# First keys as one plain product under the first layer norm, weights fetched in another order, and more products of ones

## The chip, the cores and the metric

The kernel runs on the 8 cores of one Trainium2 chip. The metric is the device time of the slowest core, in microseconds (us). All eight cores run the same program: the batch of 2 is split over two groups of four cores, and each core owns 64 of the 256 rows of one batch element. Nothing is exchanged between cores.

## The reference, cut to what matters

Eight residual blocks follow each other, each behind a layer norm. The change touches blocks 0 to 3:

```
x = x + quantised_matmul(layernorm(x), ctx)           # block 0
x = x + gated_ffn(layernorm(x), gate_w, up_w, down_w) # block 1: 1376 inner columns
x = x + attention(layernorm(x), ctx, Wq, Wk, Wv, Wo)  # block 2: 32 heads, 4 heads of keys
x = x + experts(layernorm(x), gate_w, expert_w)       # block 3: 8 experts, the best 2 chosen
```

Block 0 rounds its two factors to 8-bit numbers with zero points, so its product needs row sums of x and column sums of ctx beside the main product. In block 2 the keys are `[ctx, layernorm(x)] @ Wk`: the 512 rows of ctx are known from the start, the 256 rows of x only after block 1. Behind them come another attention, a feed-forward block with 4-bit weights, a cross attention and a router.

## The kernel before, in words

The program is a list of steps, one list for each block (`start_steps`, `ffn_steps`, `attention1_steps`, ...). Every engine walks the same list in the same order and does its own part of each step; semaphores with counted values order the engines. So a step's place in the list sets where its work stands in the queue of every engine, SyncE's DMA queue too.

Most products are made of three. A 32-bit operand is split into `hi` (rounded to the matmul's fast 32-bit form, by ScalarE) and `lo` (the rest, by VectorE), and `mm3` (lines 748 to 750) multiplies hi by hi, lo by hi and hi by lo. `low_last` (lines 766 and 770) takes the products that need no `lo` of one operand first. Some later steps use one plain 32-bit product for each tile instead.

- Block 0 (`start_steps`): VectorE normalises and rounds x, TensorE turns it (line 810), and ScalarE scales ctx, which VectorE rounds in four pieces (`quantise`). The step `sums` multiplies the pieces with ones (line 819, into `cz`, line 1400) and takes row sums (line 824, into `row_bias`, lines 1402 and 1403). VectorE raises the first tile of X by both (line 1406). ScalarE and then GpSimd do it for the second tile (lines 1172 and 1690). `qmm` (line 831) adds the main product to X.
- The first weights of block 1, `FIRST`, are in slot A. Their `lo` is made by GpSimd (line 1657), because `piece` gives it that whole load.
- Block 1 (`ffn_steps`): TensorE turns both tiles of the normalised x (`xnT`, line 810). ScalarE writes `H_hi` and VectorE `H_lo`. Then eleven tiles follow: `GU` i makes gate and up, `D` i the down product. The weights of GU alternate between slots A and B. Each slot is refilled by a DMA that waits until its `lo` is made (line 704, semaphore `lo_A` or `lo_B`). ScalarE's step `context` copies ctx, turned, into `H_hi` (line 1176); `lows` makes the low parts later. Just ahead of the last `D` stands `K 0 0`, the first head of keys over the 512 rows of ctx.
- Block 2 (`attention1_steps`): 64 units of scores, softmax and values, with the other keys placed beside them: `K 1 0` at unit 1 and `K 1 1` at unit 4.
- `warm` issues bf16 products of ones with ones whose result nobody reads. Before, it stands at three late layer norms and at one softmax (`WARMING`).

Of the kernel before, what the change touches and what calls it, by code (L numbers as in the profile page):

```python
# [90 lines left out]
WARMING = {"xT6": 12, "ct": 5, "xT7": 12, "rt": 8}  # L91
# [28 lines left out]
def piece(step):  # L120

    _, load, i, n = step
    size = width_of(load) // n

    share = 1 if load == FIRST else POOL_SHARE.get(array_of(load), 0)
    return i * size, i * size + int(size * share), i * size + size
# [18 lines left out]
def adds(step):  # L145
# [21 lines left out]
    if k == "QN":  # L167
        return {"g_full": 1, "g_done": 1, "q_ln": 1, "rq": 1}
    if k in ("V", "PV", "q"):
        return {"g_full": 1, "g_done": 1, "hi": 1}  # L170
# [73 lines left out]
def start_steps():  # L244
    return [("start",), *followed(0, [[]] * TT), ("scale",), *[("xqT", tt) for tt in range(TT)], ("quantise",),
            *loaded("A", "w_gu", 0), ("sums",), *followed(1, [[("qmm", tt)] for tt in range(TT)]),
            ("W", ("dn0", "w_dn", 0)), ("W", ("B", "w_gu", 1))]


def ffn_steps():  # L250
# [6 lines left out]
    out = [("begin",), *turned(1), *split(("dn0", "w_dn", 0)), *split(("B", "w_gu", 1)), ("context",), ("GU", 0), ("IL", 0), *gu(2), *dn(1), ("W", ("C", "w_k2", 0))]  # L257
# [11 lines left out]
    return out + [("K", 0, 0), ("D", IT - 1), *followed(2, [[("Yadd", tt)] for tt in range(TT)])]  # L269


def attention1_steps():
# [23 lines left out]
    beside = {0: [("V", CT + 1, 0)], 1: [("K", 1, 0)], 4: [("K", 1, 1)]}  # L296
# [140 lines left out]
def build_program(nc, ins, out, blocks=8):  # L437
    ctx = ExitStack()
    with ctx:
# [227 lines left out]
        def _(sp):  # L667
            c = Counts()

            def do(step, block):  # L670
# [5 lines left out]
                elif k == "context":  # L676
# [66 lines left out]
        def _(pe):  # L743
# [54 lines left out]
            def do(step, block):  # L798
                k = step[0]
                if k in ("xnT", "xqT", "xT"):  # L800
                    tt = 0 if k == "xT" else step[1]
                    if block == 0 and tt == 0:
                        pe.wait_ge(sem("const"), 1)
                    t = bank_t()
                    if k == "xT" and block > 5:
# [9 lines left out]
                elif k == "sums":  # L815

                    for kt in range(CT):
                        pe.wait_ge(sem("cq"), kt + 1)
                        m = nc.tensor.matmul(Y[0], ones_bf[:, :], ctx_q[:, kt, :], start=kt == 0, stop=kt == CT - 1)
                    m.then_inc(sem("csum"), 1)  # L820
                    pe.wait_ge(sem("t_done"), c.at("t_done"))
                    for tt in range(TT):
                        for kt in range(KT):
                            m = nc.tensor.matmul(Y[2][:, 2 * tt:2 * tt + 2], xq_T[:, kt, tt * P:tt * P + P],
                                                 ones_bf[:, 0:2], start=kt == 0, stop=kt == KT - 1)
                    m.then_inc(sem("rowsum"), 1)
# [6 lines left out]
                elif k == "GU":  # L833

                    i = step[1]
                    w_ = weights("AB"[i % 2])
                    inner_hi[0] = c.at("hi", 1)
                    g = bank_g()
                    if i == 0:
                        pe.wait_ge(sem("hi"), c.at("hi"))  # L840
                        for which in range(2):
                            group = [(over(w_, lambda t: t[:, kt * 2 * P + which * P:kt * 2 * P + which * P + P]), over(H, lambda h: h[:, kt, SC:KV]))
# [43 lines left out]
                elif k == "K":  # L886
# [3 lines left out]
                    if g_ == 0:  # L890
                        pe.wait_ge(sem("ctx_lo"), KT) if n == 0 else pe.wait_ge(sem("t_done"), c.at("t_done"))
# [6 lines left out]
                    m.then_inc(sem("g_full"), 1)  # L898
                elif k == "KT":
# [44 lines left out]
                elif k == "S":  # L944
                    u = step[1]
                    if block == 2:
                        r = u % 8
                        kv = u // (8 * GROUPS // KV_HEADS[2])
                        pe.wait_ge(sem("g_done"), max(keys_done[kv], queries_done[r // 4]))
                        at = (r // 2 % 2) * SQ + (r % 2) * P  # L950
# [199 lines left out]
        def _(act):  # L1150
# [3 lines left out]
            def do(step, block):  # L1154
# [151 lines left out]
        def _(dve):  # L1306
# [21 lines left out]
            def do(step, block):  # L1328
# [69 lines left out]
                elif k == "sums":  # L1398
                    dve.wait_ge(sem("csum"), 1)
                    ts(cz[:, :], Y[0], derived[:, 6:7], None, ALU.mult).then_inc(sem("cz"), 1)  # L1400
# [398 lines left out]
```

## Time and profile before

| | |
|---|---|
| Time, three runs | 700.9 us median (700.64 to 701.49) |
| Profiled execution, its own time | 701.52 us |
| Its span (slowest core, core 2) | 699.7 us |
| Spans of the eight cores | 686.7 to 699.7 us |
| TensorE busy | 656.3 us, 94% of the span |
| TensorE's clock, 40 slices | full but for one slice of 17.5 us, the second, at 7 tenths |
| VectorE, ScalarE, GpSimd busy | 64%, 49%, 17% of the span |

The span runs from the first to the last instruction of a core. The own time is what the device took for that execution, 1.8 us more. All rows of a timeline or a chain are of core 2. "PEclk" is the clock that TensorE was granted: 1.00 is 2.4 GHz and 0.50 is 1.2 GHz. Before the first change of the clock in a core's record it reads 1.00 whatever it was.

### The profile page before, as it was taken

The numbers are of one execution on the slowest core, as the hardware profiler recorded it, in microseconds if no ns is written. First come the engines' busy times: TensorE is split into PE (matmuls) and PEld (weight loads), VectorE is DVE, ScalarE is ACT, GpSimd is POOL, SyncE is SP. The second block draws the span as 40 slices with busy tenths as digits, with TensorE's granted clock in tenths as the row PEclk, the third lists the DMA queues.
The fourth block names the chain that finished last, engine by engine and source line by source line (L and its number), as shares of the span: only waits on it lengthen the run. The fifth ranks groups of instructions, "written<-read, shape, count | busy, mean of one in ns | idle before, by whom it ended". The sixth has DMA issues, their size and how long they took to land.

```text
span 699.7 us, 10149 instructions; the slowest of 8 cores (686.7 to 699.7 us)
## 1 busy us (share of the span) xinstructions
PE 656.3 (94%) x3818; PEld 555.2 (79%) x3818; DVE 447.2 (64%) x828; ACT 340.7 (49%) x746; POOL 121.5 (17%) x123
## 2 busy tenths in 40 slices
PE   2799899999999999999999899998998999999896
PEld 1599688988888988898887688886987889868653
DVE  5677647686776687668685768424455438778523
ACT  3456436566665566556564344434566447411101
POOL 2200001122222122212221000001331235600000
PEclk9799999999999999999999999999999999999999
DMA  7456500211111111111103343117133446497900
GB/s 226 151 181 185 207 1 16 106 61 60 61 61 61 61 61 60 62 60 61 61 1 121 115 169 138 60 52 249 61 121 121 181 129 233 133 334 233 254 26 8
DMA packets 15632, 79.49 MB, mean 114 GB/s; under 512 B 2336, under 2 KB 2592, under 8 KB 8544
## 3 DMA queue, kind: packets, MB, share of 16 engines
q1 hardware_dynamic: 15584, 78.84, 33.7%
q8 instruction: 31, 0.51, 0.3%
q14 instruction: 17, 0.14, 0.1%
HBM read 78.70 MB, written 0.13 MB: 113 GB/s over the span
## 4 chain that ended last, share of the span: by engine, by line
PE 72%; DVE 13%; DMA 6%; issue 5%; ACT 3%; POOL 0%; SPq 0%; POOLq 0%; ACTq 0%; DVEq 0%
PE banks L748 16%; PE banks L750 16%; PE banks L749 16%; PE banks L976 7%; PE banks L766 5%; PE banks L934 3%; PE banks L770 3%; DMA scale<-in_scale_w 2%; DMA raw_C<-in_w_k 1%; PE banks L1007 1%; DVE w_A_lo L1458 1%; DMA raw_B<-in_w_v 1%; DVE w_B_lo L1458 1%; PE banks L1074 1%; ACT w_B_hi L1195 1%
## 5 line engine op out<-in xcount | busy, mean ns | idle before, releaser
L1703 POOL TENSOR_SCALAR prob<-prob,rinv 128x768 f32<-128x768 f32 x80 | 72.5, 909 | 347.8 <-DVE rinv L1492 347.8
L1277 ACT ACTIVATE PT_hi<-banks 128x384 fp32r<-128x384 f32 x160 | 69.8, 490 | 53.2 <-PE banks L976 53.0
L1322 DVE TENSOR_TENSOR PT_lo<-banks,PT_hi 128x384 fp32r<-128x384 f32 x160 | 81.1, 549 | 0.7 <-ACT PT_hi L1277 0.7
L976 PE MATMUL banks<-ident,prob 128*128 128x128 f32 x480 | 66.6, 274 | 5.2 <-DVE PT_lo L1322 4.6
L976 PEld LDWEIGHTS banks<-ident,prob 128*128 128x128 f32 x480 | 53.9, 140 | 9.5 <-issue 5.8
L1480 DVE TENSOR_REDUCE nbias<-banks 128x1 f32<-128x768 f32 x64 | 60.1, 940 | 0.0
L1270 ACT ACTIVATE prob<-banks,nbias 128x768 f32<-128x768 f32 x64 | 58.0, 906 | 3.7 <-DVE nbias L1480 2.9
L748 PE MATMUL banks<-KX_hi,QX_hi 128*128 128x512 f32 (+1 forms) x160 | 56.0, 350 | 0.0
L749 PE MATMUL banks<-KX_lo,QX_hi 128*128 128x512 f32 (+1 forms) x160 | 54.3, 340 | 0.0
L750 PE MATMUL banks<-KX_hi,QX_lo 128*128 128x512 f32 (+1 forms) x160 | 54.3, 339 | 0.0
L748 PE MATMUL banks<-PT_hi,VX_hi 128*128 128x512 f32 (+1 forms) x144 | 53.2, 369 | 0.0
L750 PE MATMUL banks<-PT_hi,VX_lo 128*128 128x512 f32 (+1 forms) x144 | 51.1, 355 | 0.0
L749 PE MATMUL banks<-PT_lo,VX_hi 128*128 128x512 f32 (+1 forms) x144 | 51.0, 354 | 0.0
L1195 ACT ACTIVATE w_B_hi<-raw_B 128x512 fp32r<-128x512 f32 (+2 forms) x58 | 47.6, 836 | 4.6 <-PE banks L750 3.5
L748 PE MATMUL banks<-H_hi,w_A_hi 128*128 128x256 f32 x168 | 48.4, 288 | 0.1
L750 PE MATMUL banks<-H_hi,w_A_lo 128*128 128x256 f32 x168 | 47.3, 281 | 0.0
L749 PE MATMUL banks<-H_lo,w_A_hi 128*128 128x256 f32 x168 | 47.1, 280 | 0.0
L1685 POOL TENSOR_TENSOR rstd<-var,neg_half 128x1 f32<-128x1 f32 x13 | 8.3, 638 | 211.9 <-DVE var L1357 211.9
L1458 DVE TENSOR_TENSOR w_B_lo<-raw_B,w_B_hi 128x512 fp32r<-128x512 f32 (+2 forms) x46 | 39.8, 871 | 5.6 <-ACT w_B_hi L1195 5.4
L1458 DVE TENSOR_TENSOR w_A_lo<-raw_A,w_A_hi 128x512 fp32r<-128x512 f32 (+2 forms) x46 | 39.8, 872 | 4.6 <-ACT w_A_hi L1195 4.6
L1195 ACT ACTIVATE w_A_hi<-raw_A 128x512 fp32r<-128x512 f32 (+2 forms) x47 | 36.4, 783 | 10.5 <-PE banks L770 7.5
L1322 DVE TENSOR_TENSOR OX_lo<-banks,OX_hi 128x512 fp32r<-128x512 f32 x16 | 11.1, 692 | 43.0 <-ACT OX_hi L1282 43.0
(289 smaller groups left out, 1607.9 us busy)
## 6 DMA issues: line engine op xcount, KB each, us to landing
raw_B<-in_w_o SPq DMA_DIRECT2D x15, 1024.0 KB, 4.9
raw_A<-in_w_q SPq DMA_DIRECT2D x12, 1024.0 KB, 4.9
scale<-in_scale_w SPq DMA_DIRECT2D x6, 1024.0 KB, 13.1
raw_A<-in_w_ex SPq DMA_DIRECT2D x4, 1024.0 KB, 5.8
raw_B<-in_w_ex SPq DMA_DIRECT2D x4, 1024.0 KB, 5.9
raw_A<-in_w_gu SPq DMA_DIRECT2D x6, 512.0 KB, 3.9
raw_C<-in_w_k SPq DMA_DIRECT2D x3, 1024.0 KB, 7.8
raw_Q<-in_w_q SPq DMA_DIRECT2D x3, 1024.0 KB, 8.0
```

Of the source, the lines that this page charges most:

```text
L748: nc.tensor.matmul(o, a[0], b[0], start=start, stop=False)
L749: nc.tensor.matmul(o, a[0], b[1], start=False, stop=False)
L750: return nc.tensor.matmul(o, a[1], b[0], start=False, stop=stop)
L766: nc.tensor.matmul(o, a[p], b[q], start=i + j == 0, stop=False)
L976: m = nc.tensor.transpose(t[:, m_ * P:m_ * P + P], probs(block, u)[:, kk:kk + P], ident[:, :])
L1195: copy(w[slot][0][:, at:end], raw[slot][:, at:end], ACT.Copy).then_inc(sem("hi_" + slot), 1)
L1270: copy(probs(block, u)[:, :], S[u % 2], ACT.Exp, bias=nbias[:, u % 4:u % 4 + 1], scale=scale, accum_out=rsum[:, u % 4:u % 4 + 1]).then_inc ...
L1277: copy(turned_probs(block, u, 0, half), src, ACT.Copy).then_inc(sem("hi"), 1)
L1322: tt_(dst, src, f32(hi_), ALU.subtract).then_inc(sem(done), 1)
L1458: tt_(w[slot][1][:, at:end], raw[slot][:, at:end], f32(w[slot][0][:, at:end]), ALU.subtract)\
L1480: nc.vector.reduce_max(nbias[:, u % 4:u % 4 + 1], S[u % 2], AX.X, negate=True).then_inc(sem("bias"), 1)
L1703: nc.gpsimd.tensor_scalar(p[:, :], p[:, :], rinv[:, u % 4:u % 4 + 1], 1.0, ALU.mult, ALU.mult)\
```

## The change

Seven edits:

1. **First keys** (`Kp`, `KE`). The 12 split products of `K 0 0` are gone. Instead 4 plain 32-bit products of the raw weights with the raw turned ctx stand behind `qmm`, ahead of the turning of x; they write bank 3 and wait for the DMAs of ctxT and of slot C. ScalarE and VectorE split the result into `KX_hi` and `KX_lo` in block 1. `K 1 0` moves to the place of `K 0 0`, and `K 1 1` from unit 4 to unit 1.
2. **Fetches.** SyncE issues ctxT, two small arrays and slot C (1 MB) right behind ctx, ahead of the weights of slots A, dn0 and B.
3. **First `lo` of slot A.** VectorE makes it, in two halves (`LW`) ahead of and behind the two splits of x; GpSimd makes it no longer. ScalarE makes its `hi` behind `qmm`.
4. **`sums`.** The row sums stand between the second and the third column sum, and VectorE makes `row_bias` before `cz`.
5. **GpSimd's shift** of the second tile also waits for VectorE's instruction on the first (`lifted`).
6. **Products of ones:** 18 ahead of the first turning of x, 3 ahead of the second, one behind each of three column sums, and 8 ahead of the first turning at the experts.
7. TensorE's first step now also waits for the semaphore `folds` of GpSimd.

```
-WARMING = {"xT6": 12, "ct": 5, "xT7": 12, "rt": 8}
+WARMING = {"x0": 18, "x1": 3, "sums": 1, "layer1": 0, "layer3": 8, "xT6": 12, "ct": 5, "xT7": 12, "rt": 8}
...
-            *loaded("A", "w_gu", 0), ("sums",), *followed(1, [[("qmm", tt)] for tt in range(TT)]),
-            ("W", ("dn0", "w_dn", 0)), ("W", ("B", "w_gu", 1))]
+            ("fetch",), ("W", ("C", "w_k2", 0)), ("W", FIRST), ("sums",), *followed(1, [[("qmm", tt)] for tt in range(TT)]),
+            ("W", ("dn0", "w_dn", 0)), ("W", ("B", "w_gu", 1)), ("HI", FIRST, 0, 1), ("Kp",)]
...
-    out = [("begin",), *turned(1), *split(("dn0", "w_dn", 0)), *split(("B", "w_gu", 1)), ("context",), ("GU", 0), ("IL", 0), *gu(2), *dn(1), ("W", ("C", "w_k2", 0))]
+    out = [("begin",), ("LW", 0), *turned(1), ("LW", 1), ("KE",), *split(("dn0", "w_dn", 0)), *split(("B", "w_gu", 1)), ("context",), ("GU", 0), ("IL", 0), *gu(2), *dn(1)]
...
-    return out + [("K", 0, 0), ("D", IT - 1), *followed(2, [[("Yadd", tt)] for tt in range(TT)])]
+    return out + [("K", 1, 0), ("D", IT - 1), *followed(2, [[("Yadd", tt)] for tt in range(TT)])]
...
-    beside = {0: [("V", CT + 1, 0)], 1: [("K", 1, 0)], 4: [("K", 1, 1)]}
+    beside = {0: [("V", CT + 1, 0)], 1: [("K", 1, 1)]}
...
                     if k == "xqT":
+                        warm(Y[1], WARMING["x" + str(tt)])
+                    if k == "xnT" and block == 3 and tt == 0:
+                        warm(t, WARMING["layer3"])
...
+                elif k == "Kp":
+                    pe.wait_ge(sem("dma_ctxT"), 16)
+                    pe.wait_ge(sem("dma_C"), 16)
+                    for kt in range(KT):
+                        m = nc.tensor.matmul(Y[3], raw["C"][:, kt * D:kt * D + HD], ctxT_raw[:, kt, :], start=kt == 0, stop=kt == KT - 1)
+                    m.then_inc(sem("first_keys"), 1)
+                    warm(Y[1], WARMING["layer1"])
...
+                elif k == "KE":
+                    act.wait_ge(sem("first_keys"), 1)
+                    copy(KX[0][0][:, 0:SC], Y[3], ACT.Copy).then_inc(sem("hi"), 1)
...
+                elif k == "LW":
+                    hi_, lo_, src = (t[:, 0:SLOT // 2].rearrange("p (k w n) -> p k w n", k=KT, w=2)[:, :, step[1], :] for t in (*w["A"], raw["A"]))
+                    dve.wait_ge(sem("hi_A"), 1)
+                    tt_(lo_, src, f32(hi_), ALU.subtract).then_inc(sem("lo_A"), 1)
+                elif k == "KE":
+                    split_lo(KX[0][1][:, 0:SC], Y[3], KX[0][0][:, 0:SC], "keys_split")
...
                     pool.wait_ge(sem("cz"), 1)
+                    pool.wait_ge(sem("lifted"), 1)
```

**TensorE, from the start of the program to the turning of x in block 1.** Of before (behind the first wait; a row is one instruction or several alike, and the bracket holds its waits):

```order
L810 MATMUL banks<-ident,xn 128x128 [waits xn,t_done,const]
L810 MATMUL banks<-ident,xn 128x128 x3
L810 MATMUL banks<-ident,xn 128x128 [waits xn,t_done]
L810 MATMUL banks<-ident,xn 128x128 x3
L819 MATMUL banks<-ctx_q,ones_bf 128x512 [waits cq] x4
L824 MATMUL banks<-ones_bf,xq_T 128x2 [waits t_done]
L824 MATMUL banks<-ones_bf,xq_T 128x2 x7
L831 MATMUL banks<-ctx_q,xq_T 128x512 [waits g_done]
L831 MATMUL banks<-ctx_q,xq_T 128x512 x3
L831 MATMUL banks<-ctx_q,xq_T 128x512 [waits g_done]
L831 MATMUL banks<-ctx_q,xq_T 128x512 x3
L810 MATMUL banks<-ident,xn 128x128 [waits xn,t_done]
```

and of the changed kernel, where line 795 is `warm`, 821 the turning, 837 the column sums and 921 the plain product, with the row sums at 833 and `qmm` at 845:

```order
L833 MATMUL banks<-ones_bf,xq_T 128x2 [waits t_done]
L833 MATMUL banks<-ones_bf,xq_T 128x2 x7
L837 MATMUL banks<-ctx_q,ones_bf 128x512 [waits cq]
L795 MATMUL banks<-ones_bf 128x512
L837 MATMUL banks<-ctx_q,ones_bf 128x512 [waits cq]
L845 MATMUL banks<-ctx_q,xq_T 128x512 [waits g_done]
L845 MATMUL banks<-ctx_q,xq_T 128x512 x3
L845 MATMUL banks<-ctx_q,xq_T 128x512 [waits g_done]
L845 MATMUL banks<-ctx_q,xq_T 128x512 x3
L921 MATMUL banks<-ctxT_raw,raw_C 128x512 [waits dma_C,dma_ctxT]
L921 MATMUL banks<-ctxT_raw,raw_C 128x512 x3
L821 MATMUL banks<-ident,xn 128x128 [waits xn,t_done]
```

The row sums stand two column sums earlier, and the four plain products stand between `qmm` and the turning, with the waits for two DMAs.

**VectorE, from the rounded ctx to the weights of block 1.** Of before:

```order
L1400 TENSOR_SCALAR cz<-banks,derived 128x512 [waits csum]
L1402 TENSOR_SCALAR row_bias<-banks,derived 128x2 [waits rowsum]
L1403 TENSOR_SCALAR row_bias<-row_bias,derived 128x2 [waits dve]
L1406 SCALAR_TENSOR_TENSOR X<-X,row_bias,cz 128x512 [waits cz,row_bias]
L1412 SCALAR_TENSOR_TENSOR X<-banks,derived,X 128x512 [waits g_full,dve]
```

and further on, behind the second tile's statistics:

```order
L1357 TENSOR_SCALAR var<-mean_var 128x1 [waits dve]
L1373 TENSOR_SCALAR xn<-X,mean_var,rstd 128x512 [waits rstd] x2
L1322 TENSOR_TENSOR H_lo<-banks,H_hi 128x4x128 [waits hi] x2
L1458 TENSOR_TENSOR w_dn_lo<-raw_dn,w_dn_hi 128x512 [waits hi_dn0]
L1458 TENSOR_TENSOR w_B_lo<-raw_B,w_B_hi 128x1024 [waits hi_B]
```

and of the changed kernel:

```order
L1430 TENSOR_SCALAR row_bias<-banks,derived 128x2 [waits rowsum]
L1431 TENSOR_SCALAR row_bias<-row_bias,derived 128x2 [waits dve]
L1433 TENSOR_SCALAR cz<-banks,derived 128x512 [waits csum]
L1436 SCALAR_TENSOR_TENSOR X<-X,row_bias,cz 128x512 [waits cz,row_bias]
L1443 SCALAR_TENSOR_TENSOR X<-banks,derived,X 128x512 [waits g_full,lifted]
```

and further on:

```order
L1387 TENSOR_SCALAR var<-mean_var 128x1 [waits dve]
L1403 TENSOR_SCALAR xn<-X,mean_var,rstd 128x512 [waits rstd] x2
L1472 TENSOR_TENSOR w_A_lo<-raw_A,w_A_hi 128x4x128 [waits hi_A]
L1352 TENSOR_TENSOR H_lo<-banks,H_hi 128x4x128 [waits hi] x2
L1472 TENSOR_TENSOR w_A_lo<-raw_A,w_A_hi 128x4x128 [waits hi_A]
L1352 TENSOR_TENSOR KX_lo<-banks,KX_hi 128x512 [waits hi]
L1496 TENSOR_TENSOR w_dn_lo<-raw_dn,w_dn_hi 128x512 [waits hi_dn0]
L1496 TENSOR_TENSOR w_B_lo<-raw_B,w_B_hi 128x1024 [waits hi_B]
```

`row_bias` stands ahead of `cz`. Behind the layer norm three instructions are new, all ahead of `w_B_lo`, which `GU` 1 waits for: the two halves of `w_A_lo` and `KX_lo`.

## Rows read from the trace of the kernel before

**Rows 1.** The page: engines' busy time, share and count of instructions

```profile
PE 656.3 (94%) x3818; PEld 555.2 (79%) x3818; DVE 447.2 (64%) x828; ACT 340.7 (49%) x746; POOL 121.5 (17%) x123
```

**Rows 2.** Span and mean granted clock of each core

```profile
core 0: 686.7 us, clock 0.989
core 1: 699.0 us, clock 0.984
core 2: 699.7 us, clock 0.982
```

**Rows 3.** Windows of core 2: us, busy (x) by engine, PEclk, DMA share, GB/s

```profile
20.00:24.00 4.00, 0.15 (x1) 0.18 (x2) 3.50 (x9) 0.00 (x0) 2.05 (x3) 0.82 0.60 185
...
30.00:32.00 2.00, 2.00 (x12) 2.00 (x11) 0.00 (x0) 0.10 (x1) 0.00 (x0) 0.50 0.68 207
...
36.50:75.00 38.50, 38.50 (x274) 36.09 (x273) 27.30 (x43) 23.87 (x40) 0.00 (x0) 1.00 0.65 204
100.00:300.00 200.00, 198.81 (x1217) 176.14 (x1217) 144.29 (x275) 121.42 (x255) 40.92 (x45) 1.00 0.17 59
```

**Rows 4.** Chain that ended last, core 2, first part: start us, us, what

```profile
16.17 0.62 PE banks L819
...
17.79 0.95 DVE row_bias L1403
...
18.77 0.76 DVE X L1406
...
23.85 2.10 PE banks L810 x8
```

**Rows 5.** Timeline of core 2 in the start: start us, us, engine, line, operation

```profile
16.36 2.35 POOL L1657 TENSOR_TENSOR w_A_lo<-raw_A,w_A_hi 128x1024 fp32r<-128x1024 f32 x1 [6.29 <-ACT w_A_hi L1195]
...
16.83 3.00 PE L831 MATMUL banks<-ctx_q,xq_T 128*128 128x512 bf16 x8
```

**Rows 6.** Timeline of core 2 under the first layer norm

```profile
24.15 0.55 DVE L1373 TENSOR_SCALAR xn<-X,mean_var,rstd 128x512 f32<-128x512 f32 x1 [0.44 <-POOL rstd L1685]
...
26.67 0.69 DVE L1322 TENSOR_TENSOR H_lo<-banks,H_hi 128x512 fp32r<-128x512 f32 x1 [0.30 <-ACT H_hi L1210]
...
26.71 0.55 PE L766 MATMUL banks<-H_hi,w_A_hi 128*128 128x256 f32 x1 [0.78 <-ACT H_hi L1210]
...
28.06 1.23 DVE L1458 TENSOR_TENSOR w_B_lo<-raw_B,w_B_hi 128x1024 fp32r<-128x1024 f32 x1
...
31.97 0.41 PE L748 MATMUL banks<-H_hi,w_B_hi 128*128 128x256 f32 x1
```

**Rows 7.** DMA issues of core 2's first 80 us, KB each, us to landing

```profile
raw_A<-in_w_gu SPq DMA_DIRECT2D x6, 512.0 KB, 3.9
...
ctxT_raw<-in_ctxT SPq DMA_DIRECT2D x1, 1024.0 KB, 13.5
```

**Rows 8.** Timeline of core 2: the second keys' first product, and the next step

```profile
112.61 0.48 PE L748 MATMUL banks<-H_hi,w_C_hi 128*128 128x512 f32 x1
...
115.50 0.39 PE L748 MATMUL banks<-KX_hi,QX_hi 128*128 128x512 f32 x1
```

**Rows 9.** Timeline of TensorE, core 2: plain products, and the next piece

```profile
613.92 3.70 PE L1017 MATMUL banks<-raw_B,OXP 128*128 128x512 f32 x8 [2.37 <-DVE OXP L1524]
617.46 0.82 PE L976 MATMUL banks<-ident,prob 128*128 128x128 f32 x6
```

**Rows 10.** Timeline of TensorE, core 2: twelve products of ones

```profile
670.18 2.75 PE L791 MATMUL banks<-ones_bf 128*128 128x512 bf16 x12
```

**Rows 11.** Timeline of core 2 ahead of the experts

```profile
384.98 0.63 PE L770 MATMUL banks<-w_B_hi,OX_lo 128*128 128x512 f32 x2
...
387.43 0.63 PE L810 MATMUL banks<-ident,xn 128*128 128x128 f32 x4 [1.82 <-DVE xn L1373]
```

**Rows 12.** Windows of core 2 at the first expert, columns as in rows 3

```profile
391.00:392.00 1.00, 1.00 (x5) 0.76 (x4) 0.66 (x3) 1.00 (x2) 0.00 (x0) 0.58 0.00 0
...
394.00:396.00 2.00, 2.00 (x14) 1.81 (x13) 0.00 (x0) 0.00 (x0) 0.00 (x0) 0.85 0.22 29
```

More of the change, by code:

```diff
@@ L123, in piece @@
     size = width_of(load) // n
-    share = 1 if load == FIRST else POOL_SHARE.get(array_of(load), 0)
+    share = POOL_SHARE.get(array_of(load), 0)
     return i * size, i * size + int(size * share), i * size + size
@@ L168, in adds @@
         return {"g_full": 1, "g_done": 1, "q_ln": 1, "rq": 1}
+    if k == "KE":
+        return {"hi": 1}
+    if k == "LW":
+        return {"lo_A": 1}
     if k in ("V", "PV", "q"):
@@ L817, in do @@
                     for kt in range(CT):
+                        if kt == CT - 2:
+                            pe.wait_ge(sem("t_done"), c.at("t_done"))
+                            for tt in range(TT):
+                                for i in range(KT):
+                                    m = nc.tensor.matmul(Y[2][:, 2 * tt:2 * tt + 2], xq_T[:, i, tt * P:tt * P + P],
+                                                         ones_bf[:, 0:2], start=i == 0, stop=i == KT - 1)
+                            m.then_inc(sem("rowsum"), 1)
                         pe.wait_ge(sem("cq"), kt + 1)
                         m = nc.tensor.matmul(Y[0], ones_bf[:, :], ctx_q[:, kt, :], start=kt == 0, stop=kt == CT - 1)
+                        if kt < CT - 1:
+                            warm(Y[1], WARMING["sums"])
                     m.then_inc(sem("csum"), 1)
[L821 to L826, printed above, removed]
                 elif k == "qmm":
@@ L835, in do @@
                     i = step[1]
-                    w_ = weights("AB"[i % 2])
+                    w_ = weights("AB"[i % 2]) if i else w["A"]
                     inner_hi[0] = c.at("hi", 1)
@@ L841, in do @@
                         for which in range(2):
+                            pe.wait_ge(sem("lo_A"), which + 1)
                             group = [(over(w_, lambda t: t[:, kt * 2 * P + which * P:kt * 2 * P + which * P + P]), over(H, lambda h: h[:, kt, SC:KV]))
@@ L1403, in do @@
                     ts(row_bias[:, :], row_bias[:, :], derived[:, 4:5], None, ALU.mult).then_inc(sem("row_bias"), 1)
+                    dve.wait_ge(sem("csum"), 1)
+                    ts(cz[:, :], Y[0], derived[:, 6:7], None, ALU.mult).then_inc(sem("cz"), 1)
                     dve.wait_ge(sem("row_bias"), 1)
                     dve.wait_ge(sem("cz"), 1)
-                    chain(stt(X[:, 0, :], X[:, 0, :], row_bias[:, 0:1], cz[:, :], ALU.add, ALU.add))
+                    stt(X[:, 0, :], X[:, 0, :], row_bias[:, 0:1], cz[:, :], ALU.add, ALU.add).then_inc(sem("lifted"), 1)
+                    dve.wait_ge(sem("lifted"), 1)
                 elif k == "qmm":
```

14 lines of the change are left out of this document (9 added, 5 removed).

## The prediction

> **What bounds the kernel now.** I read the page first. TensorE is busy for 656.3 of the 699.7 us [rows 1], and that share is an average, so the windows come next. From 36.5 to 75 us (block 1) TensorE has no idle time at all, and from 100 to 300 us (block 2) it is busy 198.81 of 200 us at full clock [rows 3]. In both stretches a product less is its time less, and nothing on VectorE or ScalarE is worth anything by itself. It is otherwise in the first 33 us. There the chain of work runs through VectorE: the last column sum at 16.17, a tiny `row_bias` of 0.95 us at 17.79, the raised X at 18.77, the turning of x at 23.85 [rows 4]. TensorE is busy 0.15 us between 20 and 24 us [rows 3]. Its clock falls in that stretch (0.82 on average, from 1.00 to 0.50), is at 0.50 (1.2 GHz) from 30 to 32 us, and is back at 1.00 in the next row, from 36.5 us [rows 3]. So the 24 products of `GU` 0, from 26.71 to the first of `GU` 1 at 31.97 [rows 6], run at half pace, 5.26 us. A last look goes to the cores: core 2 is the slowest, core 1 is 0.7 us behind it, and core 0 is 13 us shorter [rows 2]. A gain must reach cores 1 and 2 both.
>
> **Part by part, on core 2.**
>
> *The start.* From the last column sum to the raised X pass 2.60 us: a product of 0.62, `cz` of about 0.75, and `row_bias`, whose second instruction takes 0.95 us for 2 columns [rows 4]. GpSimd's `w_A_lo` runs from 16.36 for 2.35 us, to 18.71 [rows 5], and `row_bias` ends at 18.74. The changed kernel has `row_bias` ahead of `cz` and no GpSimd work there, so 1.38 us should be left, a gain of 1.2 us. Lower bound 0.8: each column sum now has a product of ones of 0.43 us (low clock) behind it, and the row sums stand in the row, which can make the last one late by 0.4 us. GpSimd's shift now starts behind the raised X, some 0.7 us later than it could. It ends well ahead of its reader, which also stands behind a statistics step, so I cost it at nothing; uncovered it would cost those 0.7 us.
>
> The Trainium skill has a rule for the long `row_bias`: in "SBUF — State Buffer", section "Who interferes with whom", VectorE and GpSimd share a port pair that one of them holds for a whole instruction. The two ends, 18.71 and 18.74, agree with it. By it the first half of `w_A_lo`, now a VectorE instruction with two SBUF inputs, could also be held up by GpSimd's split of the gate weights. Without the rule `row_bias` would be 0.95 us long in its new place too, but under the wait for the column sum; the gain would be about the same.
>
> *The plain keys.* Eight plain 32-bit products take 613.92 to 617.46, 0.44 us each [rows 9]; four are 1.8 us, or 3.5 at the low clock. `qmm` starts at 16.83 and takes 3.00 us [rows 5], so they run from 19.8 to 21.6. The turning would start at 23.85 less 1.2, at 22.65, so they are covered. At the low clock they end at 23.3 and push it by 0.7 us, half the lower end below. They need ctxT and slot C. Before, ctxT was issued at 4.41, landed 13.5 us later [rows 7] and was the last of 3.75 MB; now slot C is the last of 3.5 MB, so I expect it at 16 to 18 us, ahead of 19.8. Slot A's first `hi` (4.0 MB) is needed at 23.5, the `hi` of slot B at 26.
>
> *Turning and `GU` 0.* The turning starts 1.2 us earlier. Four turned tiles take 0.63 us at the high clock [rows 11] and eight with their wait 2.10 at the low one [rows 4]; I take 0.4 for that, so `GU` 0 starts at 26.71 less 1.6, 25.1. At the high clock it needs half of 5.26, 2.6 us, and ends at 27.7. Now VectorE is late: behind the second xn (24.15 and 0.55, so 24.7, now 23.5) it has six instructions of about 0.69 us, that of `H_lo` (two halves of `w_A_lo`, two `H_lo`, `KX_lo`, `w_dn_lo`), and 1.23 us of `w_B_lo` [rows 6]. That is 5.4 us, to 28.9. So `GU` 1 starts at 28.9 instead of 31.97, and its own first products at the low clock are gone (0.4, an estimate: it is low at 32 us, so some six products of 0.22 us halve). Upper end: 3.5 us gained. Lower end: the clock is low all through `GU` 0, which then ends at 25.5 + 5.26 = 30.7; 1.3 us gained. Which of them depends on whether the clock stays up between the plain keys (21.6) and 25.1, where only eight turned tiles run; before, it fell in a stretch of 4 us with nothing [rows 3]. I expect it to fall on some of the slow cores and take 2.5, the middle.
>
> The refill of slot A waits for its `lo`, and is issued at about 26 instead of 18.7. It takes 3.9 us [rows 7] and lands at 30; its `hi` can't start before the first `inner_hi`, about 30.6. So it is covered by 0.6 us. `w_A_lo` then ends at about 33.0, when TensorE ends `D` 0. This is a tie; it may cost 0 to 0.5.
>
> *The keys.* `K 1 0` in block 2 takes from 112.61 to 115.50 [rows 8]; its place at the end of block 1 was held by 12 alike. One set of 12 is gone, in stretches where TensorE never waits: 2.8 us (a 0.1 us gap belongs to the change of step). ScalarE and VectorE keep as many instructions. `K 1 1`, three units earlier, has the same neighbours and costs nothing. Bounds 2.6 to 2.9.
>
> *The experts.* TensorE ends at 385.6 and waits to 387.43 [rows 11]. Twelve products of ones take 2.75 us [rows 10], eight 1.83: they fill the gap exactly, and may delay the turning by 0.1. The low clock comes later: it falls inside 391 to 392 and is back inside 394 to 395 [rows 12]. What stands ahead of the fall are products of 8 columns and turned tiles, and these stay. About 3.4 us at half pace cost 1.6. I take a gain of 0.3; bounds 1.6 gained, and 1.6 lost where the eight run at the low clock (3.4 us).
>
> The Trainium skill's "TensorE: Matmul & The Clock Gate", section "Why this matters for your kernels", advises against idle gaps between bursts of products. By it alone the eight would keep the clock up, and the sum would be lower by 1.3. The row of 391 us shows a fall with TensorE busy 1.00 of 1.00 us [rows 12], which speaks against so simple a use.
>
> The 18 and 3 products ahead of x fill waiting. They start behind `folds` (2.4 us); at low clock all 18 end by 10.1, and the first x comes at 11.1 on core 2. Cost nothing.
>
> **Sum:** 2.5 + 2.8 + 0.3 = 5.6 us. The profiled execution took 701.52; 695.9 remain. It lies 0.6 above the median of the runs, 700.9, so I predict **695.3**. About 1.4 us (0.2%) can be told from no change.
>
> **Rivals.**
>
> *A, the clock stays up*, in `GU` 0 and at the experts on both slow cores: 3.5 + 2.8 + 1.6 = 7.9, 693.0 us. For it: TensorE is nearly always busy from 13 us on. Against: the eight turned tiles alone between 21.6 and 25.1. The page on the clock gate named above would make this the plain outcome.
>
> *B, the products of ones do nothing:* the clock is low through `GU` 0. 1.4 + 2.8 + 0 = 4.2, 696.7 us. For it: a stretch as thin as the one in which the clock fell before.
>
> *C, given back later.* Slow cores have stretches at low clock in blocks 4 to 7, and core 2 is 13 us behind core 0 at the end [rows 2] though their clocks differ by 0.007. Work that moves by 6 us meets the clock and other cores' transfers elsewhere: one or two more stretches of 1.6 us give 697 to 698.5.
>
> *D, slower than before.* The plain products wait for slot C ahead of both turnings in TensorE's queue, and all of block 1 is behind these. They may end at 22.65 free of charge, so C must land by 20.9. Each microsecond later is one lost. The gain of 5.6 is used up at 26.5, and 1.4 us slower means a landing at 27.9, 11 us behind what rows 7 suggest: 702.5 us or more.
>
> **How the numbers follow.** Forecast 0.50 (its own range 694 to 696.2); A 0.17; B 0.18; C 0.11; D 0.04. D alone is slower; of C a small part reaches 699.5, so same is 0.03. The range goes from A's to C's end, 692.6 to 698.3; it leaves out D, the tail of C and deeper gains, about 0.15 together.
>
> **What would show it.** Right: no 12 products of 512 columns at block 2's unit 1, four of 0.44 us ending ahead of the turning; `row_bias` under 0.3 us; `GU` 1 starting at 29 to 31 behind `w_B_lo` or `GU` 0; block 2 shorter by 2.8 us on every core. Wrong: the turning waiting for the plain products; a wait for `w_A_lo` in each tile of block 1; a slowest core whose lead at 100 us is gone by 660.

## The result and the profile after

The changed kernel takes **693.73 us** (median of 7 runs, 691.93 to 707.17), the kernel before 700.64 (7 runs beside them). The ratio is 0.9901, with a 95% interval of 0.9876 to 0.9926: 6.9 us less, where 5.6 were forecast and 695.3 us predicted. In some executions a few cores run at a lower clock and the time is longer (707.17 us here); the ratios leave these out. The profiled execution took 695.71 us, 5.8 less than that of before.

Two cores of the profiled execution (span and mean granted clock, as in [rows 2]):

```profile
core 1: 693.9 us, clock 0.989
core 2: 680.0 us, clock 1.000
```

The slowest core is now core 1, and core 2, the slowest of before, is 14 us ahead of it. So the sum of a stage's gains must not be read off one core of each execution. I compare stages on all eight cores instead. A mark is the start of one instruction of VectorE or TensorE in a timeline, counted from the core's first statistics instruction on x, and the table has the mean over the cores, in us. Single rows below are of core 1, set beside core 2 of before (the slowest of each):

| Stage | before | after | difference |
|---|---|---|---|
| x arrived to first X raised | 11.53 | 10.74 | -0.8 |
| to the turning of x in block 1 | 16.61 | 15.84 | -0.8 |
| to the first product of `GU` 0 | 19.47 | 18.68 | -0.8 |
| to the first gated tile | 25.31 | 22.52 | -2.8 |
| to the second gated tile | 28.97 | 27.36 | -1.6 |
| to the end of block 1 (first `Yadd`) | 74.44 | 72.99 | -1.45 |
| `Yadd` to the first normalised x of block 3 | 303.89 | 301.81 | -2.1 |
| from there to the experts' weights | 12.51 | 11.14 | -1.4 |
| to block 4's `qvar` | 81.94 | 81.58 | -0.4 |
| from there to the router | 208.85 | 207.04 | -1.8 |

The table shows a gain that is won and partly lost again: 2.8 us at the first gated tile, of which 1.2 are gone one tile later. (A gated tile is what VectorE makes of one `GU`.) The rows add up to 7.1 us, as the spans of all eight cores shrink by 7.1 us in the mean; that of the slowest shrinks by 5.8.

VectorE of core 1 in the start (start us, us, engine, line, operation; compare [rows 4]):

```profile
16.13 0.28 DVE L1430 TENSOR_SCALAR row_bias<-banks,derived 128x2 f32<-128x2 f32 x1
16.44 0.23 DVE L1431 TENSOR_SCALAR row_bias<-row_bias,derived 128x2 f32<-128x2 f32 x1
16.89 0.75 DVE L1433 TENSOR_SCALAR cz<-banks,derived 128x512 f32<-128x512 f32 x1 [0.22 <-PE banks L837]
17.75 0.75 DVE L1436 SCALAR_TENSOR_TENSOR X<-X,row_bias,cz 128x512 f32<-128x512 f32 x1
```

The second instruction of `row_bias` takes 0.23 us instead of 0.95 [rows 4], and from the last column sum (16.47) to the raised X pass 1.28 us instead of 2.60. But core 2 of before, with its 0.95, was the exception. The other seven cores of that execution had 0.55 us there and 2.21 us in all; core 1:

```profile
16.25 2.50 POOL L1657 TENSOR_TENSOR w_A_lo<-raw_A,w_A_hi 128x1024 fp32r<-128x1024 f32 x1 [5.74 <-ACT w_A_hi L1195]
...
18.23 0.55 DVE L1403 TENSOR_SCALAR row_bias<-row_bias,derived 128x2 f32<-128x2 f32 x1
```

GpSimd's instruction ends at 18.75 and `row_bias` at 18.78. The two ends lie within 0.04 us of each other on all eight cores.

TensorE of the same core from the column sum to `GU` 1:

```profile
16.47 0.38 PE L837 MATMUL banks<-ctx_q,ones_bf 128*128 128x512 bf16 x1
16.69 1.89 PE L845 MATMUL banks<-ctx_q,xq_T 128*128 128x512 bf16 x8
18.86 3.67 PE L921 MATMUL banks<-ctxT_raw,raw_C 128*128 128x512 f32 x8 [0.28 <-DMA raw_C<-in_w_k]
22.84 0.63 PE L821 MATMUL banks<-ident,xn 128*128 128x128 f32 x4 [0.31 <-DVE xn L1403]
23.83 0.63 PE L821 MATMUL banks<-ident,xn 128*128 128x128 f32 x4 [0.36 <-DVE xn L1403]
25.68 0.36 PE L770 MATMUL banks<-H_hi,w_A_hi 128*128 128x256 f32 x1 [1.22 <-ACT KX_hi L1253]
...
28.87 0.38 PE L752 MATMUL banks<-H_hi,w_B_hi 128*128 128x256 f32 x1
```

Three things are to be seen. The four plain products take 3.67 us (18.86 to 22.53), and the profile has two records for each, "x8". Only 0.31 us of waiting for `xn` is left behind them (0.05 to 0.84 us on the eight cores). They began only when slot C had landed, at 18.73 us. `GU` 0 waits last for ScalarE's `KX_hi` of line 1253, the split of the new keys. And from 25.68 to 28.87 it takes 3.19 us instead of 5.26 [rows 6].

The clock of core 1 (windows: us, busy (count) of PE, PEld, DVE, ACT, POOL, then PEclk, DMA share, GB/s; compare [rows 3]):

```profile
12.00:16.00 4.00, 3.34 (x19) 1.69 (x18) 3.80 (x11) 2.64 (x5) 0.00 (x0) 0.59 0.87 247
17.00:21.00 4.00, 3.71 (x13) 1.55 (x12) 3.75 (x7) 0.67 (x2) 1.76 (x2) 1.00 0.87 316
20.00:24.00 4.00, 3.34 (x12) 1.39 (x11) 3.39 (x10) 1.55 (x2) 1.93 (x4) 1.00 0.18 74
30.00:32.00 2.00, 2.00 (x18) 2.00 (x17) 0.43 (x2) 0.75 (x2) 0.00 (x0) 1.00 0.67 128
```

From 20 to 24 us TensorE is busy for 3.34 us instead of 0.15, and the clock is 1.00 from 17 us on, at 2.4 GHz, where before it fell to 0.50 in this stretch and was still there at 30 to 32 us [rows 3]. It holds through `GU` 0 on all eight cores of this execution: from its first product to the first gated tile pass 3.84 us on each, where before it was 5.45 to 6.01.

What takes 1.2 us back at the second tile, on core 1 (issue on SyncE's queue, ScalarE's `hi`, VectorE's `lo`):

```profile
26.51 0.33 SPq L708 DMA_DIRECT2D raw_A<-in_w_gu  x1
31.67 1.06 ACT L1222 ACTIVATE w_A_hi<-raw_A 128x1024 fp32r<-128x1024 f32 x1 [1.21 <-DMA raw_A<-in_w_gu]
32.76 1.23 DVE L1496 TENSOR_TENSOR w_A_lo<-raw_A,w_A_hi 128x1024 fp32r<-128x1024 f32 x1 [1.85 <-ACT w_A_hi L1222]
```

and TensorE's waits of this core, 20 to 80 us:

```profile
PE banks L770 <- ACT KX_hi L1253: 1.2, 1, 1.2
...
PE banks L752 <- DVE w_A_lo L1496: 0.7, 1, 0.7
```

The refill of slot A is issued only at 26.51, behind both halves of `LW`, and lands 5.1 us later. ScalarE stands waiting for it, with its part of the second gated tile (`silu`) behind, and `GU` 2 waits 0.7 us for the `lo` (0.55 in the mean, up to 0.9, and not at all on core 0).

### The profile page after: what moved, and what is told of

It is laid out like the page before. It is cut to its first block, busy times and chain, and to the rows that moved or that the text cites. A ratio compares the mean times of both kernels' runs of the same rounds, so it can differ in the third digit from the quotient of the medians.

```text
span 693.9 us, 10206 instructions; the slowest of 8 cores (680.0 to 693.9 us)
## 1 busy us (share of the span) xinstructions
PE 659.6 (95%) x3846; PEld 552.8 (80%) x3846; DVE 447.1 (64%) x830; ACT 340.2 (49%) x746; POOL 119.0 (17%) x122
## 4 chain that ended last, share of the span: by engine, by line
PE 69%; DVE 12%; DMA 8%; issue 5%; ACT 3%; POOL 2%; SPq 0%; POOLq 0%; ACTq 0%; DVEq 0%
PE banks L752 16%; PE banks L754 15%; PE banks L753 15%; PE banks L1003 6%; PE banks L770 5%; PE banks L959 3%; PE banks L774 2%; DMA scale<-in_scale_w 2%; DMA raw_C<-in_w_k 2%; DMA pk<-in_packed_w 1%; DVE w_A_lo L1496 1%; PE banks L1034 1%; DVE PT_lo L1352 1%; DVE w_B_lo L1496 1%; DMA raw_B<-in_w_v 1%
```

## The experiments

Twelve runs. The first four were made on one chip beside 17 runs of the kernel before (699.8 us), the next four on another beside 35 (699.0); the changed kernel was not run there. Beside the last four, on a third chip, the kernel before took 713.7 us. Their times tell little, and only their stages up to the experts are read. Stages are means over the eight cores, as in the table above.

**The changed kernel again**, as the measure for the others.

> The changed kernel again, as the partner of the runs beside it. Ratio to before 0.990, so 6.9 us less. In its profile: the first product of block 1's third tile (GU 2) waits 0.7 to 1.1 us for the refill of slot A on most cores; the stage from the first xn to the experts' weights takes 10.2 or 11.7 us, where before it took 11.8 or 13.2.

693.93 us, ratio 0.9914 (0.989 to 0.9938). End of block 1 at 72.86 us, block 2 301.81, the experts' stage 10.95. In this execution `GU` 0 is not at full clock everywhere: from its first product to the first gated tile pass 3.84 us on six cores, but 5.15 on core 1 and 6.00 on core 7. The wait of `GU` 2 was expected to be 0.7 to 1.1 us on most cores. It is 0.52 in the mean: 1.07 and 0.65 on two cores, 1.78 on one, and zero on three.

**All new products of ones left out.**

```
-WARMING = {"x0": 18, "x1": 3, "sums": 1, "layer1": 0, "layer3": 8, ...
+WARMING = {"x0": 0, "x1": 0, "sums": 0, "layer1": 0, "layer3": 0, ...
```

> The changed kernel without the new products of ones, at the start and at the experts (nothing else differs). Theory 1, they hold up the clock: the column sums and qmm run at half pace, GU 0 runs at 0.21 us for a product instead of 0.12 on most cores, the experts' stage takes 11.8 or 13.2 us; 3 to 5 us slower than the changed kernel, ratio to before 0.995 to 0.997. Theory 2, the plain keys alone fill TensorE enough: GU 0 still at 0.12 us, less than 1.5 us lost, and that at the experts.

694.18 us, ratio 0.9907 (0.9878 to 0.9936), the same as with them. `GU` 0 runs at full clock on every core (3.84 us to the first gated tile, eight times), so it isn't the ones at the start that hold the clock there. What they do is seen ahead of it. Without them the last column sum runs at half pace on every core (0.61 us) and `qmm` takes 2.8 to 3.6 us (1.89 in the changed kernel on core 1), the plain keys start 1 us later, and the turning comes at 16.38 us instead of 15.86. The plain keys then end where the turning starts, with at most 0.07 us between them. With the ones this gap is up to 0.83 us.

The end of block 1 nevertheless comes earlier without them, at 72.26 us instead of 72.86. `GU` 2 waits on no core. The refill is issued 0.3 us later than with the ones (19.79 us from the first statistics, against 19.49), but lands in 3.6 us in the mean instead of 4.7. Core 1:

```profile
25.82 0.33 SPq L708 DMA_DIRECT2D raw_A<-in_w_gu  x1
...
29.57 1.04 ACT L1222 ACTIVATE w_A_hi<-raw_A 128x1024 fp32r<-128x1024 f32 x1
```

Why it lands sooner isn't shown. The experts' stage is 12.53 us instead of 10.95: there the ones do something. The total, which is the same, is made of both.

**The first keys as split products again.**

```
-    ... ("HI", FIRST, 0, 1), ("Kp",)]
+    ... ("HI", FIRST, 0, 1)]
-    return out + [("K", 1, 0), ("D", IT - 1), ...
+    return out + [("K", 0, 0), ("D", IT - 1), ...
-    beside = {0: [("V", CT + 1, 0)], 1: [("K", 1, 1)]}
+    beside = {0: [("V", CT + 1, 0)], 1: [("K", 1, 0)], 4: [("K", 1, 1)]}
```

> The changed kernel with the keys as before: 12 split products at the end of block 1, K 1 0 at unit 1 of block 2, no plain products under the layer norm; fetches and products of ones stay. Theory 1, TensorE bounds blocks 1 and 2: their time from the first down sum to the first xn of the experts is 2.8 us longer on every core. Beside that, with nothing on TensorE between qmm and the turning, the clock may fall there: GU 0 at 0.21 us and 1 to 2 us more. In all 3 to 5 us slower than the changed kernel. Rival, the 12 products were covered by VectorE or ScalarE in block 2: under 1 us.

The split of the result (`KE`) and the wait for it go with them. 696.53 us, ratio 0.9959 (0.9932 to 0.9986). Without the plain keys 2.6 us of the gain go, a little less than the 3 to 5 expected. Block 2 takes 303.90 us, as before the change, and 2.1 more than with them, where 2.8 were expected. And `GU` 0 is at half pace again, on all eight cores; on core 1 in these windows (columns as above):

```profile
18.00:21.00 3.00, 0.00 (x0) 0.00 (x0) 2.79 (x9) 1.06 (x1) 1.22 (x2) 0.87 0.47 186
21.00:24.00 3.00, 2.07 (x8) 1.43 (x8) 2.23 (x4) 0.93 (x2) 1.38 (x3) 0.50 0.00 0
24.00:27.00 3.00, 2.63 (x12) 2.66 (x13) 2.71 (x5) 3.00 (x6) 0.00 (x0) 0.50 0.16 38
```

TensorE does nothing from 18 to 21 us, the clock falls inside that stretch and stays at 0.50.

**Work of no use in the place of the plain keys.** Split keys as just above, but with 17 products of ones where the plain ones stood (3.83 us, on core 1 from 17.60 to 21.43).

```
+    pe.wait_ge(sem("dma_C"), 16)
+    warm(Y[1], 17)
```

> The changed kernel with the first keys as twelve split products again (as in the run before, which had nothing in the place of the plain products), but with 17 products of ones where the four plain products stood, the same 3.7 us of TensorE. Theory (any work of TensorE in that place holds the clock, so the plain keys are worth their 12 products and beside that the clock): the clock of all cores stays at 1.00 through GU 0, the first gated tile comes at about 22.5 us behind the arrival of x instead of 23.9, block 2 keeps its 303.9 us, and the kernel takes about 695.3 us, half of what the split keys cost. Rival (the earlier fall was chance, or it hangs on something else in the changed order): the clock falls at 21 to 24 us again and the time is that with the split keys, about 696.5.

695.17 us, ratio 0.9927 (0.9903 to 0.995). Core 1, the same windows:

```profile
18.00:21.00 3.00, 3.00 (x15) 1.36 (x14) 2.86 (x6) 1.06 (x1) 1.69 (x2) 1.00 0.46 175
21.00:24.00 3.00, 1.69 (x11) 0.84 (x8) 2.49 (x7) 0.92 (x2) 1.39 (x3) 1.00 0.00 0
24.00:27.00 3.00, 2.62 (x22) 2.65 (x23) 2.74 (x5) 3.00 (x6) 0.00 (x0) 1.00 0.12 19
```

`GU` 0 runs at full clock on all cores, and the first gated tile comes at 21.90 us instead of 23.93, the end of block 1 at 71.52 instead of 73.41. Block 2 keeps its 303.87 us. (The intervals of the two totals overlap; the stages don't.) So the two gifts of the plain keys are separate: work in that gap keeps the clock, of use or not, and the keys themselves take 2.1 us out of block 2. This kernel also shows the price of the new split: `GU` 0 starts at 18.06 us instead of 18.68, as nothing in its way waits for `KX_hi`.

**GpSimd's shift let go.** The wait for VectorE's instruction on the first tile (edit 5) taken out.

```
-                    pool.wait_ge(sem("lifted"), 1)
```

> The changed kernel, but GpSimd's shift of the second tile does not wait for VectorE's instruction on the first tile, as before the change. Theory (the shift is off the path, the wait costs and brings nothing): within 0.2% of the changed kernel, 693 to 695 us, the shift 0.7 us earlier. Rival (GpSimd's instruction beside VectorE's slows this one down, on the path): VectorE's raising of the first tile takes 1.5 to 2 us instead of 0.8, and everything behind it is 0.7 to 1.2 us later.

The rival is what the trace shows. VectorE and GpSimd of core 5:

```profile
17.42 1.85 DVE L1436 SCALAR_TENSOR_TENSOR X<-X,row_bias,cz 128x512 f32<-128x512 f32 x1
17.45 1.27 POOL L1728 TENSOR_TENSOR X<-X,cz 128x512 f32<-128x512 f32 x1 [7.42 <-DVE cz L1433]
```

Started together, GpSimd's instruction takes its usual 1.27 us, and VectorE's takes 1.85 instead of 0.75: it is 1.10 us longer, on all eight cores. The turning comes at 16.96 us instead of 15.84, and the gap between the plain keys and the turning grows to 1.0 to 1.9 us. The clock falls on the six cores with a gap of 1.7 to 1.9 us and not on the two with 1.0 and 1.4 (first gated tile at 24.82, end of block 1 at 74.48). The total is 695.14 us, ratio 0.9939 (0.9916 to 0.9963); the interval overlaps that of the changed kernel, the stages don't leave a doubt.

**The kernel before, with the first `lo` on VectorE.**

```
-    share = 1 if load == FIRST else POOL_SHARE.get(array_of(load), 0)
+    share = POOL_SHARE.get(array_of(load), 0)
```

> The kernel before, with one change: the low part of the first weights is made by VectorE, where its turn comes in the list, and not by GpSimd. Theory (GpSimd's long instruction held row_bias up): the second instruction of row_bias takes about 0.2 us instead of 0.95, and the first X is raised 0.7 us earlier counted from the last column sum. Rival (0.95 us is what so small an instruction costs at this place, and the changed kernel won it by order): it stays at 0.9 us. In VectorE's list the low part takes 1.2 us ahead of the column sums' reader or behind it, so the whole may gain nothing: 699 to 701 us.

VectorE of core 1:

```profile
16.05 1.22 DVE L1458 TENSOR_TENSOR w_A_lo<-raw_A,w_A_hi 128x1024 fp32r<-128x1024 f32 x1
17.19 0.74 DVE L1400 TENSOR_SCALAR cz<-banks,derived 128x512 f32<-128x512 f32 x1
17.85 0.27 DVE L1402 TENSOR_SCALAR row_bias<-banks,derived 128x2 f32<-128x2 f32 x1
18.16 0.23 DVE L1403 TENSOR_SCALAR row_bias<-row_bias,derived 128x2 f32<-128x2 f32 x1
...
18.42 0.75 DVE L1406 SCALAR_TENSOR_TENSOR X<-X,row_bias,cz 128x512 f32<-128x512 f32 x1
```

The same instruction in the same order takes 0.23 us on all eight cores when GpSimd has nothing to do, so GpSimd's long instruction had held it (by 0.3 us on seven cores, 0.7 on one). Nothing is won by that alone, 699.61 us, ratio 1.0003 (0.9979 to 1.0027), as the 1.22 us now stand in VectorE's own list (raised X at 11.50 us, before 11.53).

This run also shows what keeps GpSimd's shift away from VectorE's X in the old order. GpSimd is free here, and yet:

```profile
19.22 1.26 POOL L1690 TENSOR_TENSOR X<-X,cz 128x512 f32<-128x512 f32 x1 [9.11 <-ACT X L1172]
```

It waits for ScalarE's part of the second tile, and ScalarE for `row_bias`, which comes last in the old order. So the shift starts 0.80 us behind VectorE's instruction, on all eight cores, here as in the kernel before. In the new order `row_bias` comes first and ScalarE is done early. Nothing but edit 5 then keeps the two apart.

**The refill of slot A earlier.** Both halves of `LW` ahead of the turning, `KE` behind `dn(1)`.

```
-    out = [("begin",), ("LW", 0), *turned(1), ("LW", 1), ("KE",), ... *gu(2), *dn(1)]
+    out = [("begin",), ("LW", 0), ("LW", 1), *turned(1), ... *gu(2), *dn(1), ("KE",)]
```

> The changed kernel with both halves of w_A_lo ahead of the splits of x, and the split of the first keys behind the refilled weights of tile 2. Theory 1, the late refill and the wait for KX_hi each hold TensorE up once: GU 0 starts 0.5 us earlier, the refill is issued 1.4 us earlier, the wait ahead of GU 2 is gone, and the last down product of block 1 ends 1.0 to 1.5 us earlier on every core; ratio to before 0.988. Rival, H_lo comes 0.7 us later and GU 0 waits for it as long: under 0.4 us gained.

SyncE and ScalarE of core 1:

```profile
24.86 0.33 SPq L708 DMA_DIRECT2D raw_A<-in_w_gu  x1
...
29.77 1.04 ACT L1222 ACTIVATE w_A_hi<-raw_A 128x1024 fp32r<-128x1024 f32 x1
```

The `hi` has no DMA to wait for any more, on any core. The refill is issued 1.7 us earlier and lands in 3.7 us instead of 4.7. `GU` 0 starts at 18.09 us (18.66 in the changed kernel run beside it), `GU` 2 at 25.68 (27.26), and the end of block 1 comes at 71.81, 1.05 us ahead. The edit does two things, and this run doesn't tell their shares apart; the run without the ones gained 0.6 us by a refill that landed sooner, with `KE` in its old place. The total is 693.04 us, ratio 0.9912 (0.9882 to 0.9942), where 0.988 was expected; it doesn't tell it from the changed kernel.

**That once more, and beside it the same without the ones at the start.**

> The earlier kernel with the low part ahead of the splits and the split of the first keys later, timed again beside the changed kernel on one chip. Theory: 1 us less than the changed kernel in the same call, as the end of block 1 showed. Rival: no difference beyond 0.3 us.

> The changed kernel with both halves of the first weights' low part ahead of the two splits of x (so the refill of slot A is issued earlier), the split of the first keys behind the whole start of block 1, and without the ones at the start (18, 3 and 3). Theory (the wait of the third gate and up product for its refill and the wait of the first one for KX_hi are gone, and the ones there do nothing): the end of block 1 about 1 us earlier than in the changed kernel, total 692.9. Rival (the early gain is given back later): within 0.1% of the changed kernel, 693.2 to 694.6.

Both end block 1 at 71.94 us, the changed kernel beside them at 72.90: the 1 us is there again, and again without the ones. With these `GU` 0 is slow on two cores (5.14 and 5.15 us to the first gated tile), without them on none. The totals are of no use (707.80 and 706.14 us; the changed kernel 707.41, before 713.66), so it stays open whether the version is faster as a whole.

**The second keys back at unit 4.** Where are the 0.7 us that block 2 lacks of its 2.8?

```
-    beside = {0: [("V", CT + 1, 0)], 1: [("K", 1, 1)]}
+    beside = {0: [("V", CT + 1, 0)], 4: [("K", 1, 1)]}
```

> The changed kernel with the second half of the second keys (K 1 1, 12 products of 256 columns, 1.5 us) at unit 4, its place before the change, so that nothing stands at unit 1. The open question: 12 products of 512 columns, 2.8 us, are gone from block 2, but it is only 2.1 us shorter. Theory (keys at unit 1 fill TensorE's time while VectorE and ScalarE work on the softmax; the wait for PT_lo behind them has grown from 0.75 to 1.09 us): without any keys there that wait grows again, by 0.5 to 1.5 us, to about 1.6 to 2.6, and block 2 takes 302.3 to 303.3 us instead of 301.8. Rival (the place is free, as the prediction had it): the same wait within 0.1 us, and 301.8 us.

TensorE's first long wait in block 2, of before (core 2), of the changed kernel (core 2) and of this one (core 1):

```profile
119.16 0.92 PE L976 MATMUL banks<-ident,prob 128*128 128x128 f32 x6 [0.75 <-DVE PT_lo L1322]
```

```profile
113.79 0.92 PE L1003 MATMUL banks<-ident,prob 128*128 128x128 f32 x6 [1.09 <-DVE PT_lo L1352]
```

```profile
111.76 0.92 PE L1003 MATMUL banks<-ident,prob 128*128 128x128 f32 x6 [0.75 <-DVE PT_lo L1352]
...
114.96 0.92 PE L1003 MATMUL banks<-ident,prob 128*128 128x128 f32 x6 [1.23 <-DVE PT_lo L1352]
```

With nothing at unit 1 TensorE waits twice for the softmax, 0.75 and 1.23 us, and block 2 takes 302.55 us instead of 301.80. So keys placed there fill a wait. In the kernel before twelve products of 512 columns filled it, now twelve of 256, and the wait is 0.34 us longer; this is half of the missing 0.7 us. Another 0.14 us is a short stop of TensorE 7 us later (0.12 to 0.15 us on each core), which the kernel before doesn't have. The last 0.2 I haven't placed. The total, 708.86 us at a ratio of 1.0057 (0.9956 to 1.0159), says nothing.

**The eight ones at the experts left out.**

> The changed kernel without the eight products of ones ahead of the first turning at the experts. Theory (they shorten the low clock behind the layer norm): the stage from the last layer norm statistics to the experts' weights takes 12.5 us on average over the cores instead of 11.0, low clock for 3.4 to 7 us on every core instead of none to 3.4, and the kernel takes 1.4 us more, 695.3. Rival (what the clock gives there is given back later, as the kernel without any of the new ones suggests): the stage is longer by 1.5 us all the same, but the total is that of the changed kernel within 0.1%, 693.5 to 694.5.

The stage takes 12.58 us, 1.4 more than with them (11.14), and every core has a stretch of low clock there. The total is 694.45 us, inside the rival's 693.5 to 694.5, but its ratio of 0.9937 (0.9909 to 0.9964) is 0.0023 above the changed kernel's 0.9914, 1.6 us, as the theory has it. The intervals overlap, and the run without any new ones has 0.9907, so it can't be told whether the 1.4 us reach the end.

**The changed kernel once more, beside the last three.**

> The changed kernel once more, so that the three others are compared with it on one chip: ratio to the kernel before 0.990 to 0.992.

707.41 us, ratio 1.0025 (0.9902 to 1.0149), too wide to say anything of the 0.990 to 0.992 expected. Its stages up to block 3 are those of the other two executions (end of block 1 at 72.90 us, block 2 301.80, experts 10.55).

## Why the prediction was right or wrong

The time lies 1.6 us below the forecast, between it and rival A (693.0), and inside the range. Its steps did less well than its sum. The three terms of the forecast, 2.5 + 2.8 + 0.3, came out as 1.45, 2.1 and 1.4. Two were too high and one too low, and 0.4 and 1.8 us came from where nothing was forecast. That the sum is so near is in good part luck.

- **`row_bias` and the raised X: right, at the low end.** 1.28 us instead of 2.60 from the last column sum (1.38 forecast). The sum itself comes some 0.15 us later in the mean, behind a product of ones, in the direction of the lower bound. The mean over the cores is 0.8, for 1.2 forecast. The forecast was read from core 2, where the instruction took 0.95 us; on the other seven cores it took 0.55, and 2.21 us passed, not 2.60. That GpSimd held the instruction is now shown, not only read off two ends.
- **GpSimd's shift at no cost: right as put, but the step was looked at from the wrong side.** I asked what a later shift costs. The question was what the old order would cost here: 1.1 us on the path and, through the longer gap, the clock. Before the change ScalarE's part of the second tile, which waits for `row_bias`, held the shift back by 0.80 us and so kept the two apart. With `row_bias` ahead of `cz` (edit 4) that is gone, and edit 5 is what keeps edit 4 from losing as much as it wins. The Trainium skill's "SBUF — State Buffer", section "Who interferes with whom", says that a VectorE instruction with two SBUF inputs contends with a GpSimd instruction that reads SBUF. The trace agrees: X and `cz` both lie there, and 1.85 is 0.75 and 1.10. The prediction quotes that section for `row_bias` and for `w_A_lo`, and not for this pair.
- **The plain keys: the cost was mis-sized by a factor of two.** "0.44 each, four are 1.8 us" read eight records as eight products. They were four: line 1044 of the changed kernel, the same code as in [rows 9], runs over `h in range(4)`. A plain 32-bit product of 512 columns takes 0.92 us at full clock, four split ones' worth of 0.23. So the four took 3.67 us, and on core 1 0.31 us of the cover was left where I had 1.1. The conclusion (covered) held by luck: the clock was up from 17 us on, so `qmm` was done over a microsecond earlier than forecast (1.89 us instead of 3.00). At the low clock they would take 7.3 us and, from 18.86, end at 26.2, which would push the turning of 22.84 by 3.4 us (an estimate), not 0.7. Slot C landed at 17.2 to 18.9 us, on four cores later than the 16 to 18 expected, and three cores waited for it, 0.2 to 0.5 us. The Trainium skill's "FP8 and Floating Point Precision", section "TensorE Precision Notes", counts four passes for true FP32; 3.67 us for sixteen passes is 0.23 each, and the trace agrees.
- **The clock in `GU` 0: right that it could fall on some cores, too many of them counted.** It fell on none in the first execution. Over the seven executions that have the ones at the start and the plain keys and leave the shift in its place it fell on 13 of 56 cores (4.9 to 6.0 us from the first product of `GU` 0 to the first gated tile instead of 3.84), against 8 of 8 before. The middle, 1.0 us lost of 3.5, was too much. It hangs on the gap ahead: with nothing in it, it falls on 8 of 8; with the plain keys and 1.7 to 1.9 us of waiting behind them, on 6 of 6; with 1.0 and 1.4 us, on none of 2; with 17 ones, on none of 8. The error in the size of the plain keys is part of it: on core 1 they ended at 22.5, not 21.6, and only 0.3 us of waiting was left to the turning. The ones at the start, which I had costed at nothing, do nothing good for it: without them it fell on none of 16. There the plain keys run later, up to the turning, so that the two runs differ in the gap too. But the gap doesn't decide it alone, as of the 13 cores two had 0.1 us or less.
- **`GU` 0 at 25.1, `GU` 1 at 28.9: on core 1 the second right (28.87), the first 0.6 late (25.68).** `GU` 0 waits for ScalarE's count, which now includes `KX_hi`. I had listed `KX_lo` on VectorE and not `KX_hi` on ScalarE. There it cost nothing that lasts, since VectorE's list bound `GU` 1. In the mean of the cores `GU` 1 starts 2.7 us earlier than before, where 3.1 were forecast.
- **The refill of slot A: wrong.** "This is a tie; it may cost 0 to 0.5". It landed 4.9 us behind its issue in the mean, not 3.9, and the second gated tile lost 1.2 us again. Moved ahead together with `KE` behind, the end of block 1 comes 1.0 us earlier, three times; landed in 3.6 us in the old place, it comes 0.6 earlier. So the time of landing counts as much as that of the issue, and what sets it is open.
- **The keys in block 2: 2.1 us, not 2.8.** The place at the end of block 1 was neutral as forecast. The place at unit 1 was not: what stands there covers a wait for the softmax.
- **The experts: 1.4 us on the stage, for 0.3 forecast,** near the bound of 1.6. Here the eight ones do matter for the clock: of eight cores three have no low stretch after, and none without them. Whether it reaches the end isn't shown.

By stages the sum is then 1.45 for the start and block 1 (2.0 to 2.5 forecast), 2.1, 1.4 and 0.4, 5.3 us to the start of block 4. The last 1.8 us come from blocks 4 to 7, which the change doesn't touch, and their cause is open. What can be said is how unsteady that part is. It takes 204 to 213 us on the eight cores of one execution. On core 1 after the change TensorE waits there as follows (460 to 694 us):

```profile
PE banks L1044 <- DVE OXP L1562: 4.0, 1, 4.0
PE banks L1003 <- DVE PT_lo L1352: 3.4, 2, 2.5
PE banks L752 <- DVE qvar L1510: 2.9, 1, 2.9
```

and core 2 (455 to 680 us) has none of the 2.9 and 0.8 of the 4.0:

```profile
PE banks L1003 <- DVE PT_lo L1352: 3.4, 2, 2.5
...
PE banks L1044 <- DVE OXP L1562: 0.8, 1, 0.8
```

Core 1's windows of 20 us around the waits of 4.0 and 2.9 us (460 to 480 and 600 to 620 us) have the clock at 0.92 and 0.91, core 2's at 1.00. The slowest core, which is the metric, is the one that meets both. Rival C had seen this part as a danger; here it gave.

## What to carry to other kernels

Price a step from the instructions in the code, not from the count in a profile's row: a plain 32-bit product costs four fast ones, so it replaces three split ones at a gain only where TensorE would wait. A gap that is filled with useful work pays twice, by the work that is gone elsewhere and by the clock of what follows; then ask which engine's count the next product waits for, and how late its buffer's refill is now issued. Where a small result is made earlier, look at which other engines wait for it, and what their next instructions will now run beside. And read a wait on all cores before pricing it: the slowest one's can be the exception.

## What the runs showed of the hardware

- Four plain 32-bit products with 512 columns appear as eight records and take 3.67 us at 2.4 GHz, sixteen times 0.23.
- A GpSimd addition that reads two tiles of 128x512 in SBUF (1.27 us), started 0.03 us behind a VectorE instruction with two such inputs, made that one take 1.85 us instead of 0.75 and was not itself slowed, on all eight cores.
- A VectorE instruction on 2 columns, started beside GpSimd's subtraction of 2.4 to 2.5 us, ended with it, after 0.55 us on seven cores and 0.95 on one. Without it the same instruction took 0.23 us on all eight.
- Products of ones between 2.5 and 16.5 us didn't keep `GU` 0 at 2.4 GHz some 10 us later (slow on 13 of 56 cores with them, on none of 16 without); 17 of them at 17.6 to 21.4 us (core 1) did, on 8 of 8.
- A transfer of 512 KB in the same place of the program landed in 3.6 us (mean of the cores) in one kernel and in 4.7 to 5.0 in five executions of others.
